# ScalarE's evacuations of projections and transposes placed behind the second half's exponentials of an attention step

## The chip, the cores and the metric

The kernel runs on all 8 cores of one Trainium2 chip. Each core computes 2 of the 16 batches and reads its own copy of the weights; the cores do not talk to each other. The metric is the device time of the slowest core in microseconds, median over runs. A core has TensorE (PE in the rows; PEld is its weight load), VectorE (DVE), ScalarE (ACT), GpSimd (POOL) and SyncE (SP), each with an in-order queue of its own, which meet only through semaphores.

## The reference

One block of a gated cross-attention layer, followed by a mixture of 8 experts with two chosen per token:

```python
def _L0_xattn_ref(x, context, ...):
    scale = DIM_HEAD ** (-0.5)                       # 16 heads of 64
    xn = layer_norm(x, ln_g, ln_b)
    cn = layer_norm(context, cln_g, cln_b)           # 1601 keys
    q = (xn @ Wq).reshape(b, n, HEADS, DIM_HEAD).transpose(0, 2, 1, 3) * scale
    kv = cn @ Wkv
    k, v = (kv[..., :DIM_HEAD], kv[..., DIM_HEAD:])  # one head of keys and values for all
    attn = jax.nn.softmax(jnp.einsum('bhid,bjd->bhij', q, k), axis=-1)
    out = jnp.einsum('bhij,bjd->bhid', attn, v).transpose(0, 2, 1, 3).reshape(b, n, INNER) @ Wo
    ff = xn @ Wff1
    h, gate = (ff[..., :FF_INNER], ff[..., FF_INNER:])
    return out + jax.nn.silu(gate) * h @ Wff2

x = x + jnp.tanh(g_xattn[0]) * _L0_xattn_ref(_layernorm(x), ctx_1024, ...)
# experts: softmax router, top 2 of 8, gelu(x @ w1) @ w2, weighted sum
x = x + jnp.tanh(g_ffn[0]) * _L0_ffn_ref(_layernorm(x), router_w, w1, w2)
```

Shapes: x is 16 x 256 x 128, the context 16 x 1601 x 128, all in float32.

## The kernel before

The queue of every engine is written out by hand, in the same step structure. A core's attention is cut into R = 8 head groups (2 batches of 4 groups, each group 4 heads by 256 queries, which makes 1024 columns), and each group into KT = 13 tiles of 128 keys (the last has 65). That gives NS = 104 steps. A step has two halves of 512 columns. Step s goes through these stages:

- TensorE computes the scores of each half into a PSUM bank (L1377 with the high parts of query and key, L1378 with the low ones). The halves rotate over 3 banks, so the scores of half i wait until half i - 3 has been read: for a first half VectorE has to have subtracted (L1017), for a second half the last exponential (L574) has to be done.
- ScalarE takes the exponentials (`exps(s, half)`): for the first half one into PH in 16 bit (L562) and one in 32 bit back into the bank (L564); for the second half one into PH (L568) and one in 32 bit into P32 (L574).
- The low part of the probabilities is the difference: VectorE computes it for the first half (L1017), GpSimd for the second (L753), and in the last 13 steps VectorE does that too (L1023).
- TensorE weighs the values with them (`weigh`, L1400, L1402, L1404, 24 small matmuls for a step), two steps after the scores.

Beside these steps a table `JOBS` places side work, each job in the step in which TensorE issues it: searches for a maximum of the next group's scores (`max`, L1282, reduced by VectorE at L973), and projections and transposes whose results must be evacuated from PSUM. The jobs take turns on 3 banks (JRING), so TensorE's job n waits until the bank of job n - 3 is free. Of the jobs of step s - 1, ScalarE evacuates in its loop step s those that it has to: 6 query projections (`q`, L1179; high part by ScalarE L469 in two instructions, low part by VectorE L785, which reads the high part), 4 transposes of the second context (`t`, L447), 4 key and value projections (`kv`, L1198; ScalarE L457 and L452, then VectorE L770, which frees the bank), 2 transposes of values (`v`, L463), 2 feed-forward outputs (`ff2`, L1286, L531), 7 transposes of an attention output (`otr`, L1306, L538), and 6 jobs of the router (`zt` L541, `lt` L543, `ltr` L547, `cwt` L549 and two `pick` L552). A `ltr` job also waits on ScalarE for logits that VectorE makes (L1012). In every other step from 88 to 102 ScalarE rounds the weights of an expert in addition (`round_expert`, L600). Behind the loop the expert layers follow, with Gelus (L582 to L593) in the place of the exponentials, expert matmuls at L1425 and L1443, and the remaining jobs in a hand-written order.

VectorE, in its loop step s, first subtracts for step s + 1 (L1017), then reduces one maximum, then serves the other jobs of step s - 1, then the other maxima of step s. SyncE copies the high queries and, once a group's maximum is found, a row of shifts. The loop of ScalarE that the change touches is this:

```python
for s in range(NS + 1):
    for half in range(2):
        if s + 1 < NS:
            exps(s + 1, half)
        else:
            gelus(s + 1 - NS, half)
        for job, n in JOBS[s - 1] if s and half == 0 else []:
            evacuate(job, n)
        if half == 0 and (s - SPLIT_AT) % 2 and SPLIT_AT <= s < SPLIT_AT + 2 * E:
            round_expert(s - SPLIT_AT)
```

Of the kernel before, what the change touches and what calls it, by code (L numbers as in the profile page):

```python
# [163 lines left out]
JOBS = plan()  # L164
# [4 lines left out]
def build(nc, x, ctx_in, ln, gates_in, Wq, Wkv, Wo, Wff1, Wff2, router_wT, w1, w2, out):  # L169
    stack = ExitStack()  # L170
    with stack:
# [202 lines left out]
        with nc.Block() as block:  # L374
# [62 lines left out]
            def _(act):  # L437
# [157 lines left out]
                def round_expert(part):  # L595

                    e, layer = divmod(part, 2)
                    raw, hi = ((w1_raw, w1_hi), (w2_raw, w2_hi))[layer]
                    act.wait_ge(experts_in[layer], 16)
                    nc.scalar.activation(hi[:, e, :], raw[:, e, :], ACT.Identity).then_inc(w_hi_done, 1)  # L600
# [7 lines left out]
# [3 lines that stand above are left out]
                            exps(s + 1, half)  # L611
                        else:
                            gelus(s + 1 - NS, half)
                        for job, n in JOBS[s - 1] if s and half == 0 else []:
                            evacuate(job, n)
                        if half == 0 and (s - SPLIT_AT) % 2 and SPLIT_AT <= s < SPLIT_AT + 2 * E:
                            round_expert(s - SPLIT_AT)
# [934 lines left out]
```

## Time and profile before

| what | value |
|---|---|
| runs of the kernel before | 394.36, 394.76, 396.46 us; median 394.76 us |
| profiled execution | 397.86 us, its span on the slowest core 396.1 us |
| spans of the eight cores | 393.4 to 396.1 us |
| mean granted TensorE clock of a core | 0.987 to 0.995 of full speed |
| TensorE busy | 345.5 us, 87% of the span |
| VectorE busy | 315.4 us, 80% |
| ScalarE busy | 299.9 us, 76% |
| GpSimd busy | 139.8 us, 35% |

The span runs from the first to the last instruction of the slowest core. The score steps lie between about 45 and 335 us of it, the experts behind them. Times of rows are microseconds from the span's start.

### The profile page before, as it was taken

Reading aid. Unit: us, or ns where it says so; the run is one execution under the profiler, and the core shown is the slowest. Engines: PE = TensorE matmul, PEld = TensorE weight load, DVE = VectorE, ACT = ScalarE, POOL = GpSimd, SP = SyncE. Lnnn points to the kernel's source line nnn. Section 1 sums busy time; section 2 is a strip of 40 time slices with the busy share of each in tenths; the row PEclk is TensorE's granted clock in tenths of the full one; section 3 lists DMA queues with packets and bytes.
Section 4 is the critical chain, followed back from the end, with each engine's and each line's share of the span. In section 5 each row is a group of like instructions: output and inputs, shape, how many; then the busy total and the mean of one; then the engine's idle time right before and its main releaser. Section 6 shows DMA issues by size and latency. Waiting matters only on the chain.

```text
span 396.1 us, 9542 instructions; the slowest of 8 cores (393.4 to 396.1 us)
## 1 busy us (share of the span) xinstructions
PE 345.5 (87%) x3802; PEld 275.9 (70%) x3802; DVE 315.4 (80%) x674; ACT 299.9 (76%) x582; POOL 139.8 (35%) x151
## 2 busy tenths in 40 slices
PE   0389787889989998999999999899778789989995
PEld 0355466768877776787887788788656567978894
DVE  3889795688779879986995798797899887686675
ACT  1475756667988897898877889889578979758782
POOL 3206534675658343444434354444331000000000
PEclk9999999999999999999999999999899999999999
DMA  7433392100010021001000100100000000000000
GB/s 160 142 69 109 72 281 74 29 3 2 2 28 1 2 45 29 2 2 29 2 2 2 28 3 2 29 2 2 0 3 2 2 2 2 0 2 0 15 2 14
DMA packets 6585, 11.86 MB, mean 30 GB/s; under 512 B 1290, under 2 KB 4108, under 8 KB 6540
## 3 DMA queue, kind: packets, MB, share of 16 engines
q1 hardware_dynamic: 5196, 6.98, 7.4%
q0 software_dynamic: 1056, 4.19, 3.9%
q8 instruction: 30, 0.49, 0.5%
q10 hardware_dynamic: 288, 0.07, 0.1%
q14 instruction: 15, 0.12, 0.1%
HBM read 8.00 MB, written 0.26 MB: 21 GB/s over the span
## 4 chain that ended last, share of the span: by engine, by line
PE 59%; DVE 17%; ACT 9%; issue 5%; DMA 3%; DVEq 3%; POOL 2%; POOLq 1%; SPq 1%; ACTq 0%
PE PS L1377 11%; PE PS L1282 8%; PE PS L1378 8%; PE PS L1443 5%; PE PS L1425 4%; PE PS L1400 4%; DVE PL L1017 4%; PE PS L1404 3%; PE PS L1402 3%; DVE cm L973 3%; DMA ctx_sb<-ctx_dram 2%; DVE w_lo L959 2%; PE PS L1236 2%; POOL PL L753 2%; PE PS L1314 2%
## 5 line engine op out<-in xcount | busy, mean ns | idle before, releaser
L753 POOL TENSOR_TENSOR PL<-P,PH 128x512 f16<-128x512 f32 (+1 forms) x91 | 106.0, 1165 | 121.7 <-ACT P L574 117.6
L973 DVE TENSOR_REDUCE cm<-PS 128x1 f32<-128x400 f32 x224 | 119.9, 567 | 23.4 <-PE PS L1282 21.3
L1377 PE MATMUL PS<-QH,K 128*128 128x512 f32 (+1 forms) x208 | 97.3, 468 | 17.4 <-DVE PL L1017 12.2
L1400 PE MATMUL PS<-VH,PH 128*128 128x65 f16 (+1 forms) x832 | 89.1, 196 | 6.0 <-POOL PL L753 2.9
L1400 PEld LDWEIGHTS PS<-VH,PH 128*128 128x128 f16 (+1 forms) x832 | 75.0, 98 | 27.4 <-issue 16.8
L1402 PE MATMUL PS<-VL,PH 128*128 128x64 f16 (+1 forms) x832 | 88.0, 194 | 0.0
L1404 PE MATMUL PS<-VH,PL 128*128 128x65 f16 (+1 forms) x832 | 87.7, 194 | 0.0
L568 ACT ACTIVATE PH<-PS 128x512 f16<-128x512 f32 (+1 forms) x104 | 62.4, 600 | 27.5 <-PE PS L1378 26.7
L1378 PE MATMUL PS<-QL,K 128*128 128x512 f32 (+1 forms) x208 | 82.5, 397 | 0.0
L1017 DVE TENSOR_TENSOR PL<-PS,PH 128x512 f16<-128x512 f32 (+1 forms) x104 | 70.8, 681 | 14.6 <-ACT PS L564 14.1
L1404 PEld LDWEIGHTS PS<-VH,PL 128*128 128x128 f16 (+1 forms) x832 | 76.8, 98 | 0.0
L1402 PEld LDWEIGHTS PS<-VL,PH 128*128 128x128 f16 (+1 forms) x832 | 76.8, 99 | 0.0
L562 ACT ACTIVATE PH<-PS 128x512 f16<-128x512 f32 (+1 forms) x104 | 63.6, 612 | 6.6 <-PE PS L1378 6.5
L1282 PE MATMUL PS<-K,QH 128*128 128x400 f32 x224 | 66.8, 359 | 1.8 <-DVE cm L973 0.7
L564 ACT ACTIVATE PS<-PS 128x512 f32<-128x512 f32 (+1 forms) x104 | 64.8, 623 | 0.0
L574 ACT ACTIVATE P<-PS 128x512 f32<-128x512 f32 (+1 forms) x104 | 62.5, 601 | 0.0
L1377 PEld LDWEIGHTS PS<-QH,K 128*128 128x128 f32 (+1 forms) x208 | 38.5, 185 | 28.0 <-DVE PL L1017 16.2
L1282 PEld LDWEIGHTS PS<-K,QH 128*128 128x128 f32 x224 | 42.5, 190 | 17.6 <-DVE cm L973 5.6
L1378 PEld LDWEIGHTS PS<-QL,K 128*128 128x128 f32 (+1 forms) x208 | 38.8, 187 | 2.2 <-issue 0.7
L1443 PE MATMUL PS<-QH,w_hi 128*128 128x256 f32 x64 | 18.9, 295 | 2.6 <-DVE QL L1028 2.1
L1425 PE MATMUL PS<-z_hi,w_hi 128*128 128x256 f32 x64 | 18.9, 296 | 0.6 <-ACT P L585 0.4
L1186 PE MATMUL PS<-ident,ctx_sb 128*128 128x128 f32 x26 | 5.0, 323 | 15.9 <-DVE ctx_sb L836 15.9
(199 smaller groups left out, 530.3 us busy)
## 6 DMA issues: line engine op xcount, KB each, us to landing
w_raw<-w_dram POOLq DMA_DIRECT2D x2, 2048.0 KB, 16.2
QH<-QH SPq DMA_DIRECT2D x8, 256.0 KB, 2.9
K<-K SPq DMA_DIRECT2D x2, 416.0 KB, 3.8
ctx_sb<-ctx_dram SPq DMA_DIRECT2D x3, 256.0 KB, 5.6
ctx_sb<-ctx_dram SPq DMA_DIRECT2D x1, 768.0 KB, 5.9
wq_sb<-Wq_dram SPq DMA_DIRECT2D x1, 512.0 KB, 9.0
w_raw<-Wff_dram SPq DMA_DIRECT2D x1, 512.0 KB, 9.5
wo_sb<-Wo_dram SPq DMA_DIRECT2D x1, 512.0 KB, 10.5
```

The costliest lines, as they stand in the source:

```text
L562: nc.scalar.activation(PH[0:kp, s % PRING, 0:CH], half_bank(s, 0)[0:kp, :], ACT.Exp, scale=SCALE).then_inc(exp_done, 1)
L564: nc.scalar.activation(half_bank(s, 0)[0:kp, :], half_bank(s, 0)[0:kp, :], ACT.Exp, scale=SCALE).then_inc(exp_done, 1)
L574: nc.scalar.activation(P32[0:kp, s % 2, CH:GC], half_bank(s, 1)[0:kp, :], ACT.Exp, scale=SCALE).then_inc(exp_done, 1)
L753: nc.gpsimd.tensor_tensor(PL[0:kp, s % PRING, CH:GC], P32[0:kp, s % 2, CH:GC], PH[0:kp, s % PRING, CH:GC], ALU.subtract).then_inc(lo_rest, 1)
L973: dve.tensor_reduce(cm[:, m // MC, m % MC:m % MC + 1], bank[:, 0:MCHUNKS[m % MC][1]], AX.X, ALU.max).then_inc(free, 1)
L1017: dve.tensor_tensor(PL[0:kp, s % PRING, 0:CH], half_bank(s, 0)[0:kp, :], PH[0:kp, s % PRING, 0:CH], ALU.subtract).then_inc(lo_dve, 1)
L1282: mm = pe.matmul(bank[:, 0:w], QH[:, col:col + P], K1[r // G][:, c0:c0 + w], start=True, stop=True)
L1377: pe.matmul(bank, K1[b][:, ks], QH[:, c0:c0 + CH], start=True, stop=False)
L1378: pe.matmul(bank, K2[b][:, ks], QL[:, c0:c0 + CH], start=False, stop=True).then_inc(scores_done, 1)
L1400: pe.matmul(O[:, half, o0:o0 + DH + 1], hi, VH[0:kp, b, kt, :], start=(kt == 0 and k == 0), stop=False, skip_group_check=True)
L1402: pe.matmul(O[:, half, o0:o0 + DH], hi, VL[0:kp, b, kt, :], start=False, stop=False, skip_group_check=True)
L1404: mm = pe.matmul(O[:, half, o0:o0 + DH + 1], lo, VH[0:kp, b, kt, :], start=False, stop=(kt == KT - 1), skip_group_check=True)
```

## The change

In the loop of ScalarE above, the evacuations of the step's jobs are issued when `half == 1` and no longer when `half == 0`. They then stand behind the two exponentials (or Gelus) of the second half. The rounding of expert weights stays at `half == 0` and so comes ahead of them.

```diff
                             exps(s + 1, half)
                         else:
                             gelus(s + 1 - NS, half)
-                        for job, n in JOBS[s - 1] if s and half == 0 else []:
+                        for job, n in JOBS[s - 1] if s and half == 1 else []:
                             evacuate(job, n)
```

The order of TensorE, VectorE, GpSimd and SyncE is the same in both kernels, and ScalarE has the same 571 rows in both. ScalarE around the projection of the queries of head group 7, before and then with the change (L562 and L564 are the first half's exponentials, L568 and L574 the second half's, L469 the evacuation):

```order
L562 ACTIVATE PH<-PS 128x512
L564 ACTIVATE PS<-PS 128x512
L469 ACTIVATE QH<-PS 64x2x256 x2
L568 ACTIVATE PH<-PS 128x512
L574 ACTIVATE P<-PS 128x512
L562 ACTIVATE PH<-PS 128x512
```

```order
L562 ACTIVATE PH<-PS 128x512
L564 ACTIVATE PS<-PS 128x512
L568 ACTIVATE PH<-PS 128x512
L574 ACTIVATE P<-PS 128x512
L469 ACTIVATE QH<-PS 64x2x256 x2
L562 ACTIVATE PH<-PS 128x512
```

The two instructions of the evacuation have moved behind the second half's exponentials and stand directly before the next step's first half. ScalarE in the step with the transposed output of head group 6 and the first batch's router exponential (L547), before and then with the change:

```order
L564 ACTIVATE PS<-PS 128x512
L538 ACTIVATE OT<-PS 128x512
L547 ACTIVATE rt<-logits 128x2x8
L600 ACTIVATE w_hi<-w_raw 128x512
L568 ACTIVATE PH<-PS 128x512
L574 ACTIVATE P<-PS 128x512
L562 ACTIVATE PH<-PS 128x512
```

```order
L564 ACTIVATE PS<-PS 128x512
L600 ACTIVATE w_hi<-w_raw 128x512
L568 ACTIVATE PH<-PS 128x512
L574 ACTIVATE P<-PS 128x512
L538 ACTIVATE OT<-PS 128x512
L547 ACTIVATE rt<-logits 128x2x8
L562 ACTIVATE PH<-PS 128x512
```

Both jobs have moved behind the exponentials, and the rounding of an expert's weights now precedes them. ScalarE at the end of the loop, where Gelus take the place of exponentials and L552 evacuates routing weights, before and then with the change:

```order
L582 ACTIVATE QH<-PS 128x512
L585 ACTIVATE P<-PS 128x512
L552 ACTIVATE cwB<-PS 128x512
L588 ACTIVATE QH<-PS 128x512
L593 ACTIVATE P<-PS 128x512
L582 ACTIVATE QH<-PS 128x512
```

```order
L582 ACTIVATE QH<-PS 128x512
L585 ACTIVATE P<-PS 128x512
L588 ACTIVATE QH<-PS 128x512
L593 ACTIVATE P<-PS 128x512
L552 ACTIVATE cwB<-PS 128x512
L582 ACTIVATE QH<-PS 128x512
```

L552 has moved behind the second half's two Gelus.

## Rows read from the trace of the kernel before

**Rows 1.** The page, chain that ended last: share of the span by engine.
```profile
PE 59%; DVE 17%; ACT 9%; issue 5%; DMA 3%; DVEq 3%; POOL 2%; POOLq 1%; SPq 1%; ACTq 0%
```

**Rows 2.** Groups of waits: engine, line, whom it waited for: us, times, longest.
```profile
PE PS L1377 <- DVE PL L1017: 12.2, 19, 2.2
...
ACT QH L469 <- PE PS L1179: 6.0, 7, 1.5
...
ACT ffT L531 <- PE PS L1286: 4.1, 2, 2.6
...
PE PS L1377 <- ACT P L574: 2.6, 5, 0.9
```

**Rows 3.** Timeline, ScalarE at query projection 7: start, us, instruction, [idle before, releaser].
```profile
248.58 0.62 ACT L564 ACTIVATE PS<-PS 128x512 f32<-128x512 f32 x1
250.19 1.21 ACT L469 ACTIVATE QH<-PS 64x512 fp32r<-64x512 f32 x2 [0.99 <-PE PS L1179]
...
251.91 0.59 ACT L574 ACTIVATE P<-PS 128x512 f32<-128x512 f32 x1
...
252.86 0.62 ACT L564 ACTIVATE PS<-PS 128x512 f32<-128x512 f32 x1
```

**Rows 4.** Timeline, TensorE at the same place (score matmuls only).
```profile
248.89 0.40 PE L1378 MATMUL PS<-QL,K 128*128 128x512 f32 x1
...
251.67 0.40 PE L1378 MATMUL PS<-QL,K 128*128 128x512 f32 x1
252.56 0.50 PE L1377 MATMUL PS<-QH,K 128*128 128x512 f32 x1 [0.49 <-ACT P L574]
...
254.26 0.50 PE L1377 MATMUL PS<-QH,K 128*128 128x512 f32 x1
```

**Rows 5.** Timeline, VectorE at the same place.
```profile
251.32 1.38 DVE L785 TENSOR_TENSOR QL<-PS,QH 64x512 fp32r<-64x512 f32 x2
253.52 0.69 DVE L1017 TENSOR_TENSOR PL<-PS,PH 128x512 f16<-128x512 f32 x1 [0.82 <-ACT PS L564]
```

**Rows 6.** Timeline, TensorE at the other places.
```profile
113.72 0.50 PE L1377 MATMUL PS<-QH,K 128*128 128x512 f32 x1 [0.48 <-ACT P L574]
...
116.07 0.50 PE L1377 MATMUL PS<-QH,K 128*128 128x512 f32 x1 [0.52 <-DVE PL L1017]
...
132.76 1.13 PE L1198 MATMUL PS<-cnT,wkv_sb 128*128 128x512 f32 x2
...
150.66 0.50 PE L1377 MATMUL PS<-QH,K 128*128 128x512 f32 x1 [0.29 <-ACT P L574]
...
312.18 0.50 PE L1377 MATMUL PS<-QH,K 128*128 128x512 f32 x1 [0.87 <-ACT P L574]
...
313.88 0.50 PE L1377 MATMUL PS<-QH,K 128*128 128x512 f32 x1 [0.22 <-DVE PL L1017]
...
336.76 0.36 PE L1425 MATMUL PS<-z_hi,w_hi 128*128 128x256 f32 x1 [0.16 <-ACT P L593]
```

**Rows 7.** Timeline, VectorE at the other places.
```profile
115.32 0.69 DVE L1017 TENSOR_TENSOR PL<-PS,PH 128x512 f16<-128x512 f32 x1
...
132.02 0.68 DVE L770 TENSOR_TENSOR K<-PS,K 64x512 fp32r<-64x512 f32 x1
...
151.62 0.69 DVE L1017 TENSOR_TENSOR PL<-PS,PH 128x512 f16<-128x512 f32 x1 [0.21 <-ACT PS L564]
...
313.13 0.69 DVE L1017 TENSOR_TENSOR PL<-PS,PH 128x512 f16<-128x512 f32 x1 [0.28 <-ACT PS L564]
```

**Rows 8.** Timeline, ScalarE at the other places.
```profile
130.70 0.69 ACT L457 ACTIVATE cnT<-PS,vscale 64x512 f32<-64x512 f32 x1 [1.17 <-PE PS L1198]
...
310.42 0.22 ACT L547 ACTIVATE rt<-logits 128x16 f32<-128x16 f32 x1 [0.63 <-DVE logits L1012]
...
335.98 0.63 ACT L593 ACTIVATE P<-PS 128x512 f32<-128x512 f32 x1
```

**Rows 9.** Timeline, GpSimd in the step of the first feed-forward output.
```profile
67.39 1.16 POOL L753 TENSOR_TENSOR PL<-P,PH 128x512 f16<-128x512 f32 x1
```

## The prediction

> **What bounds the kernel now.** I read the chain of work that ended last first, then the groups of waits, then the timelines of TensorE, ScalarE and VectorE around each moved instruction. The chain is 59% TensorE [rows 1], so a change on ScalarE is worth only what it takes out of TensorE's idle time. The groups of waits [rows 2] show which idle time hangs on the moved work. Five times a score matmul (L1377) waits for the last second-half exponential (L574), 2.6 us in all; those are places where ScalarE was late. Nineteen times the same matmul waits for VectorE's subtraction (L1017), 12.2 us in all; there VectorE is late, mostly through work of its own. ScalarE itself waits inside its evacuations: 6.0 us in seven waits for the query projections (L469), 4.1 us in two for the feed-forward output (L531). While it waits there, the second half's exponentials stand behind it in the same queue although their scores may be ready. That order is what the change turns round.
>
> A matmul row that follows its predecessor without a wait starts about 0.16 us before the predecessor's modelled end, so a printed idle time of 0.49 costs 0.65 us.
>
> **The change, worked on one step.** No instruction is added or removed, and TensorE's, VectorE's, GpSimd's and SyncE's orders stay. On ScalarE 31 evacuation jobs, in 30 steps of the loop, move behind the two second-half exponentials of the same step. I take the step of query projection 7. Before [rows 3]: the first half's exponentials end at 249.20, ScalarE idles 0.99 us for the projection, evacuates from 250.19 to 251.40, and its second half's exponentials end at 252.50. The scores these read ended at 249.29 [rows 4], so they could have run from 249.3 to 250.4. TensorE's next score matmul that needs their bank starts at 252.56 with 0.49 idle [rows 4]; its predecessor ends at 252.07, so it would start at 251.91: 0.65 us earlier.
>
> After: exponentials 249.3 to 250.4, evacuation 250.4 to 251.65, that is 0.25 us later than before and not a whole 1.1 us later, because the exponentials fill the 0.99 us in which ScalarE idled. The following first half's exponentials start at 251.6 and end at 252.7, where before they ended at 253.48 [rows 3]. Who waits for the evacuation? VectorE's low parts of the queries, one pair of subtractions (L785) from 251.32 to 252.70 [rows 5]. They read the two evacuations one by one; the first is now done at 251.05, the second at 251.65, and VectorE wants them at 251.32 and, half of the pair later, at about 252.0, so it loses nothing. Its next subtraction for the probabilities waited 0.82 us for the first-half exponentials and starts at 253.52 [rows 5]; now it can start at 252.8 and end at 253.5. The next score matmul that needs it stood at 254.26 [rows 4] and is now wanted at 253.6. So VectorE does not take the gain back. I take 0.6 of the 0.65 us, since the queries' bank, freed at 252.70, will now be wanted at about that moment by a search matmul.
>
> **The other places where ScalarE was late**, the remaining four of the five waits [rows 2].
> - Query projection 5: the 2.6 us of the five [rows 2] less the four that have rows of their own (0.49, 0.48, 0.29, 0.87) leave 0.47 for it. Its timeline shows the pattern of projection 7, with VectorE waiting for ScalarE behind the queries. Gain 0.6.
> - Query projection 3: idle 0.48 at 113.72, but the next score matmul, at 116.07, waits 0.52 for VectorE [rows 6], whose subtraction at 115.32 had no idle time before it [rows 7]: VectorE was busy right up to it (it rounds the router's weights there). TensorE arrives earlier and waits longer. Gain 0.
> - Query projection 4: idle 0.29 at 150.66 [rows 6]. The subtraction at 151.62 had been idle only 0.21 [rows 7], so at most 0.2 can be kept. I take 0.1.
> - Transpose of head group 6 with the router's exponential: idle 0.87 at 312.18, and 0.22 more at 313.88 [rows 6]. ScalarE waited 0.63 us for VectorE's logits between them [rows 8]; now the second half's exponentials run in that time. Beyond this point VectorE decides: its subtraction at 313.13 waited for ScalarE [rows 7], with 0.28 of idle time before it and more before the instructions ahead of it. What is removed from ScalarE's path is the 0.63. Gain 0.65.
>
> **Behind the loop** the two evacuations of routing weights (L552) leave the place between the Gelus. The expert matmul at 336.76 waits 0.16 for the Gelu (L593) that ends at 336.61 [rows 6, 8]. With one 0.5 us evacuation less in front, it no longer waits. Gain 0.3, the printed 0.16 and the overlap.
>
> **What the delayed evacuations cost.** The nearest thing to a loss is the key and value projections of batch 1, four of them close together. There VectorE's low keys (L770, 132.02 to 132.70) free the bank, and the next projection on TensorE starts at 132.76 [rows 6, 7], with nothing to spare. The evacuation moves by 1.1 us less what ScalarE idled before it. Before the first ScalarE idled 1.17 us (row 130.70) [rows 8], so that one moves by 0.15; the others follow an exponential that is itself earlier now, and I get 0.1 to 0.2 for each. The sum is about 0.3 us of delay by 142, and it is absorbed in the waits on VectorE and GpSimd that follow, above all the idle time at 150.66. Cost on the end: 0, with 0.3 as its bound if nothing absorbs it, and four times 1.1, that is 4.4, if ScalarE gains no time on the way. The seven transposed outputs, the four transposed contexts and the feed-forward outputs free a bank that TensorE wants three jobs later; the later evacuation still ends before that in each case I followed through the timelines. Cost 0. SyncE's copies of the high queries start up to 0.6 us later, and a whole head group lies between them and their reader. Cost 0.
>
> **Where a stall goes and brings nothing.** The feed-forward outputs show the longest wait, 2.6 us [rows 2], and I count no gain there. GpSimd's subtraction for the second half starts at 67.39 without idle time before it [rows 9]: GpSimd is busy with the statistics of batch 1 at that point, so earlier exponentials wait for it.
>
> A rule speaks against this change. The Trainium skill (PSUM — Partial Sum Buffer, Summary: rules for kernel authors) says to evacuate promptly because PSUM is small. Row 132.76 agrees that a bank can be wanted the moment it is free; by that rule alone each of the four key projections would cost its full delay, the 4.4 us above, and the kernel would be slower. The trace has just this one cluster where it holds.
>
> **Sum.** 0.6 + 0.6 + 0 + 0.1 + 0.65 + 0.3 = 2.25 us less. The profiled execution took 397.86 us (span 396.1, 1.8 around it), so it would take 395.6. The median of the runs shown is 394.76; all the places lie behind the last common DMA and repeat on each core, so the same difference goes off it: 392.5 us, 0.57% less.
>
> **The rivals.**
> - *VectorE takes back what ScalarE gives.* For: it does so at projections 3 and 4, and it ends 12.2 us of TensorE's waits against 2.6. Against: at 253.52 it was itself waiting 0.82 us for ScalarE [rows 5]. If it takes the two 0.6 as well, 1.05 us remain; if the 0.65 goes too, 0.4: 393.7 to 394.4. No change. Chance 0.24.
> - *ScalarE's lead is worth more.* It has some 0.7 us of lead behind each query step, and a part of the nineteen waits on VectorE might have begun as lateness of ScalarE. Another 1 to 1.5 us: 391.0 to 391.5. Against: most of these waits follow the search for a maximum, whose matmuls set VectorE's time. Chance 0.10.
> - *Slower: the banks of the key projections.* VectorE's low keys stand behind high keys that now come 1.1 us later, and TensorE's ring of three banks has nothing free. It decides once ScalarE reaches these steps no earlier than before. Price 4.4, less the 2.25: 2.15 us more, 396.9. For: the row at 132.76. Against: ScalarE's own idle 1.17 in front of the first. Chance 0.07.
> - *It doesn't do what it says.* Excluded for the order, which is fixed by the program text.
>
> **How the numbers follow.** The forecast (gains between 1.4 and 3.0) has 0.59. A difference under 0.5% (2.0 us) is about what a measurement of this kernel can't tell from no change, and the forecast lies just beyond it: four fifths of its chance and all of the second rival's give faster, 0.57; the rest of it and the first rival's give no change, 0.36; slower 0.07. The range takes in the forecast's own, most of the second rival's lower end and the first rival up to 394.4: 391.2 to 394.4.
>
> **What would show it.** Right: the group of score matmuls waiting for L574 shrinks from five to one or none, the wait in front of L469 falls under 2 us in all, and the wait at 116.07 grows by the 0.64 taken ahead of it. Wrong by VectorE: the group of score matmuls waiting for L1017 grows by over 1.5 us. Wrong by the banks: waits in front of L1198 and L1306 on L770 of over 0.5 us each. The second half's exponentials should start within 0.1 us of the end of their scores or of what stands before them, in all of the 30 steps that have such a job. If they do and the time is the same, the place where TensorE waits next is the one I have mis-sized.

## The result and the profile after

The changed kernel takes 391.54 us (median of 7 runs, 389.87 to 392.62), the kernel before beside it 396.02 us (7 runs, 394.19 to 397.43). The ratio is 0.9879, with a 95% interval from 0.9849 to 0.991: 1.2% faster, where 0.57% was forecast. A second comparison on one chip gave 0.9891 (0.9851 to 0.9932). The time lies in the forecast range; the difference is twice as large as forecast. Medians here and below leave out four executions in which the cores of one die showed a lower granted clock and took 3 to 7% longer.

The profiled execution took 392.62 us; its spans are 389.1 to 390.9 us on the eight cores. The page of the changed kernel, the chain that ended last by engine:

```profile
PE 70%; DVE 14%; ACT 5%; issue 3%; DMA 3%; DVEq 2%; POOL 1%; SPq 1%; POOLq 0%
```

Against [rows 1] ScalarE fell from 9% to 5% and TensorE has more of the chain. VectorE's 17% and 14% can't be compared: this page is of core 2, the slowest now, and [rows 1] are of core 4, the slowest before; on core 2 VectorE's share was 14.5% before, so its work, of which nothing moved, has the same part of the chain. From here on all rows, of every kernel, are of core 4. Its groups of waits in the changed kernel (engine, line, whom it waited for: us, times, longest):

```profile
ACT PH L568 <- PE PS L1378: 36.7, 58, 2.8
...
PE PS L1377 <- DVE PL L1017: 12.4, 19, 2.2
...
DVE PL L1017 <- ACT PS L564: 6.2, 12, 0.9
...
ACT QH L469 <- PE PS L1179: 1.8, 1, 1.8
...
PEld PS L1282 <- DVE QL L785: 1.7, 4, 0.4
...
ACT ffT L531 <- PE PS L1286: 1.3, 2, 0.6
PEld PS L1198 <- DVE K L770: 1.2, 2, 0.6
```

The first of these groups in the kernel before:

```profile
ACT PH L568 <- PE PS L1378: 26.7, 38, 2.7
```

Three things are to be seen beside [rows 2]. The five waits of score matmuls for L574 are gone altogether. ScalarE's waits inside its evacuations shrank from 6.0 to 1.8 us (L469) and from 4.1 to 1.3 us (L531), and it waits 10 us more for scores (first row) instead: it stands at the head of its queue with nothing to do. And the waits for VectorE, which the strongest rival saw growing, are what they were, 12.2 and 12.4 us.

The step of query projection 7 in the changed kernel, first ScalarE:

```profile
245.04 0.62 ACT L564 ACTIVATE PS<-PS 128x512 f32<-128x512 f32 x1
245.78 0.60 ACT L568 ACTIVATE PH<-PS 128x512 f16<-128x512 f32 x1
246.27 0.59 ACT L574 ACTIVATE P<-PS 128x512 f32<-128x512 f32 x1
246.75 1.21 ACT L469 ACTIVATE QH<-PS 64x512 fp32r<-64x512 f32 x2
...
248.47 0.59 ACT L564 ACTIVATE PS<-PS 128x512 f32<-128x512 f32 x1
```

and TensorE and VectorE there:

```profile
247.82 0.48 PE L1377 MATMUL PS<-QH,K 128*128 128x512 f32 x1
...
248.37 0.39 PE L1377 MATMUL PS<-QH,K 128*128 128x512 f32 x1
...
248.83 0.83 PE L1282 MATMUL PS<-K,QH 128*128 128x400 f32 x2
...
250.24 0.48 PE L1377 MATMUL PS<-QH,K 128*128 128x512 f32 x1
```

```profile
247.78 1.38 DVE L785 TENSOR_TENSOR QL<-PS,QH 64x512 fp32r<-64x512 f32 x2
249.19 0.69 DVE L1017 TENSOR_TENSOR PL<-PS,PH 128x512 f16<-128x512 f32 x1
```

The 0.99 us in front of the evacuation [rows 3], the 0.49 us in front of the score matmul [rows 4] and VectorE's 0.82 us behind the low queries [rows 5] have gone. The search matmuls' pair takes 0.83 us instead of 0.52, because its second one waits for the bank that L785 frees: that is the part of the 0.65 us that is not kept.

Where the time went is read from stages. Each line below is the time from the start of one score matmul (L1377) to that of a later one, in us, median of the eight cores. "21-23" is from the second-half scores of step 21 to those of step 23; the first line starts at the weight load of the second half's first L1400 of step 7. For the kernel before it is the time, for the others the difference from it. The columns behind the first two are the kernels of the experiments; again is a second execution of the changed kernel, norm+b is norm_on_before.

```
stage          before changed again q_only all_but_q cast45 cast19 first_e ltr_only kv_early norm_first norm+b
 7-11 ff.        7.73  +0.77 +0.78   0.00   +0.77    0.00  +0.77   0.00    0.00    +0.77    0.00     0.00
21-23 proj. 3    6.35  -1.10 -1.11  -1.01    0.00   -0.64  -1.12  -1.10    0.00    -1.10   -1.10     0.00
23-26 transp.    8.24  -0.43 -0.42  +0.01   -0.43   +0.01  -0.45  -0.41   +0.01    -0.41   -0.43    +0.01
26-30 keys      10.83  -0.02 -0.02   0.00   -0.02    0.00  -0.02  -0.03    0.00    -0.26   -0.02     0.00
30-34 keys      11.54  -0.30 -0.28  +0.01   -0.30   +0.01  -0.29  -0.28   +0.01    +0.01   -0.29    +0.01
34-37 proj. 4   10.06  -0.64 -0.64  -0.62    0.00    0.00  -0.64  -0.64    0.00    -0.62   -0.64     0.00
43-49 proj. 5   15.37  -0.48 -0.49  -0.46    0.00    0.00  -0.49  -0.48    0.00    -0.49   -0.49     0.00
73-76 proj. 7    8.69  -0.52 -0.53  -0.53   -0.01   -0.01  -0.52  -0.53   -0.02    -0.53   -0.53    -0.01
76-86 norm      25.09  -0.19 -0.18  +0.06   -0.19   +0.08  -0.17  -0.18   +0.08    -0.18   -1.44    -1.08
86-91 clock     16.00  -0.24 -0.15  +0.42   -1.70   -1.35  -0.99  -1.70   -1.70    -1.70   -1.26    -1.28
91-95            9.62  +0.25 +0.39  +0.01   +0.39   +0.40  +0.39  +0.40   +0.41    +0.39   +0.06    +0.03
95-98 router     9.07  -1.14 -1.13   0.00   -1.14    0.00  -1.14  -1.13   -0.79    -1.13   -1.14     0.00
103-L1443        8.04  -0.20 -0.19   0.00   -0.20    0.00  -0.19  -0.20    0.00    -0.19   -0.19     0.00
```

The stages left out behind step 13 differ by 0.1 us at most. Between steps 11 and 13 a score matmul waits 1.0 to 1.6 us for a DMA of shifts on every core in the profiled executions of the kernel before, the changed kernel and again, and in none of the ten others, which are 1.3 us shorter by that stage alone. The kernel before and the changed one have it alike, so it is no part of the change; why it comes and goes is not shown, and it makes whole times of experiments poor evidence beside the first two. Nor is the stage 86-91, whose time goes with the clock (below), nor 91-95, which has the opposite sign where 86-91 is shorter. The rest of the changed kernel's column adds up to -4.25 us (+0.77 and -5.02), beside 4.5 us between the medians.

### The profile page after: what moved, and what is told of

The parts are those of the page before. It is cut to its first block, busy times and chain, and to the rows that moved or that the text cites. A ratio compares the mean times of both kernels' runs of the same rounds, so it can differ in the third digit from the quotient of the medians.

```text
span 390.9 us, 9542 instructions; the slowest of 8 cores (389.1 to 390.9 us)
## 1 busy us (share of the span) xinstructions
PE 347.1 (89%) x3802; PEld 278.2 (71%) x3802; DVE 309.3 (79%) x674; ACT 301.1 (77%) x582; POOL 139.4 (36%) x151
## 4 chain that ended last, share of the span: by engine, by line
PE 70%; DVE 14%; ACT 5%; issue 3%; DMA 3%; DVEq 2%; POOL 1%; SPq 1%; POOLq 0%
PE PS L1377 13%; PE PS L1378 10%; PE PS L1282 9%; PE PS L1400 5%; PE PS L1425 5%; PE PS L1443 5%; PE PS L1404 5%; PE PS L1402 5%; DVE PL L1017 3%; DVE cm L973 3%; PE PS L1236 2%; PE PS L1314 2%; DMA ctx_sb<-ctx_dram 2%; PE PS L1179 1%; POOL PL L753 1%
## 5 line engine op out<-in xcount | busy, mean ns | idle before, releaser
L753 POOL TENSOR_TENSOR PL<-P,PH 128x512 f16<-128x512 f32 (+1 forms) x91 | 105.7, 1162 | 119.0 <-ACT P L574 117.5
L973 DVE TENSOR_REDUCE cm<-PS 128x1 f32<-128x400 f32 x224 | 120.0, 568 | 29.4 <-PE PS L1282 27.6
L1377 PE MATMUL PS<-QH,K 128*128 128x512 f32 (+1 forms) x208 | 97.6, 469 | 13.6 <-DVE PL L1017 11.1
L1400 PEld LDWEIGHTS PS<-VH,PH 128*128 128x128 f16 (+1 forms) x832 | 75.8, 98 | 25.9 <-issue 16.7
L1400 PE MATMUL PS<-VH,PH 128*128 128x65 f16 (+1 forms) x832 | 89.9, 197 | 4.5 <-DVE PL L1023 3.2
L568 ACT ACTIVATE PH<-PS 128x512 f16<-128x512 f32 (+1 forms) x104 | 62.1, 597 | 38.5 <-PE PS L1378 37.2
L1378 PE MATMUL PS<-QL,K 128*128 128x512 f32 (+1 forms) x208 | 83.2, 400 | 0.0
L1017 DVE TENSOR_TENSOR PL<-PS,PH 128x512 f16<-128x512 f32 (+1 forms) x104 | 70.8, 681 | 8.3 <-ACT PS L564 7.7
L1282 PE MATMUL PS<-K,QH 128*128 128x400 f32 x224 | 67.6, 361 | 1.9 <-DVE cm L973 0.7
L562 ACT ACTIVATE PH<-PS 128x512 f16<-128x512 f32 (+1 forms) x104 | 62.7, 603 | 7.4 <-PE PS L1378 7.1
L564 ACT ACTIVATE PS<-PS 128x512 f32<-128x512 f32 (+1 forms) x104 | 63.7, 612 | 0.0
L574 ACT ACTIVATE P<-PS 128x512 f32<-128x512 f32 (+1 forms) x104 | 61.8, 594 | 0.0
L1377 PEld LDWEIGHTS PS<-QH,K 128*128 128x128 f32 (+1 forms) x208 | 38.9, 187 | 21.9 <-DVE PL L1017 14.6
L1378 PEld LDWEIGHTS PS<-QL,K 128*128 128x128 f32 (+1 forms) x208 | 39.3, 189 | 2.5 <-issue 0.9
L1443 PE MATMUL PS<-QH,w_lo 128*128 128x256 f32 x64 | 18.1, 282 | 0.0
```

Of the source, the lines that this page charges most:

```text
L562: nc.scalar.activation(PH[0:kp, s % PRING, 0:CH], half_bank(s, 0)[0:kp, :], ACT.Exp, scale=SCALE).then_inc(exp_done, 1)
L564: nc.scalar.activation(half_bank(s, 0)[0:kp, :], half_bank(s, 0)[0:kp, :], ACT.Exp, scale=SCALE).then_inc(exp_done, 1)
L568: nc.scalar.activation(PH[0:kp, s % PRING, CH:GC], half_bank(s, 1)[0:kp, :], ACT.Exp, scale=SCALE).then_inc(exp_done, 1)
L753: nc.gpsimd.tensor_tensor(PL[0:kp, s % PRING, CH:GC], P32[0:kp, s % 2, CH:GC], PH[0:kp, s % PRING, CH:GC], ALU.subtract).then_inc(lo_rest, 1)
L973: dve.tensor_reduce(cm[:, m // MC, m % MC:m % MC + 1], bank[:, 0:MCHUNKS[m % MC][1]], AX.X, ALU.max).then_inc(free, 1)
L1017: dve.tensor_tensor(PL[0:kp, s % PRING, 0:CH], half_bank(s, 0)[0:kp, :], PH[0:kp, s % PRING, 0:CH], ALU.subtract).then_inc(lo_dve, 1)
```

## The experiments

Each edit changes one to four lines of the program text. The runs of one kernel spread by some 3 us, as much as most experiments are worth; so each is read by its stages, which repeat to 0.03 us except 86-95 (and 11-13, as said above).

**Query projections alone, and all but them.** The change split in two, so that the halves can be added up. In q_only the queries' evacuations stand behind the second half and the rest stay between the halves; all_but_q is the reverse, with `!=`.

```diff
-                        for job, n in JOBS[s - 1] if s and half == 0 else []:
+                        for job, n in [x for x in JOBS[s - 1] if half == (x[0][0] == "q")] if s else []:
```

> Only the six evacuations of query projections stand behind the second half's exponentials; the other 25 jobs stay between the halves. Counted from the first row of scores of one step to that of another, against the kernel before. Theory A (ScalarE lets TensorE go earlier, and in addition GpSimd's subtractions move in time, so that VectorE's short SBUF-only instructions either run beside one, at 1.1 us, or free of one, at 0.2 us): steps 21 to 23 lose the same 1.10 us as in the changed kernel, since the router's rounding (1.15 us) no longer meets GpSimd's subtraction, and steps 43 to 49 and 73 to 76 lose 0.5 each; the step of the router's exponential (95 to 98) and the Gelus stay as before. Sum 2.1 to 2.6 us less. Theory B (only ScalarE's lateness counts, VectorE's rounding costs what it cost): steps 21 to 23 lose nothing, 43 to 49 and 73 to 76 lose 0.5 to 0.6 each, sum 1.2.

> All evacuations but those of the query projections stand behind the second half's exponentials. Theory A: steps 95 to 98 lose 1.14 us and the stretch behind step 103 loses 0.2, as in the changed kernel; steps 43 to 49 and 73 to 76 stay; steps 21 to 23 stay or nearly so, because the second half's exponentials of step 21 are again behind the queries and GpSimd's subtraction meets the rounding again (1.15 us). Sum 1.3 to 2 us less than before. Theory B gives the same sum for this kernel within 0.3 us, but then the two partial kernels add up to 3.3 us at most and not to the 5.1 us that the changed kernel gained behind step 13.

Measured: 394.06 us and 394.76 us, beside 395.05 for the kernel before. The stages add up: the gains at projections 3, 4, 5 and 7 come with the queries (2.62 us), those at the transposes, the keys, the router and the Gelus with the rest (2.09, and 0.19 in steps 76 to 86), and so does the loss of 0.77 in steps 7 to 11, in which the second feed-forward output is evacuated ([rows 9] are of the first). The gain at projection 3, forecast as nothing, is the largest of the queries'.

**What projection 3 gained.** There VectorE had been busy up to its subtraction [rows 7], so the forecast held that it could not be earlier. VectorE of the kernel before at that place:

```profile
112.48 1.38 DVE L785 TENSOR_TENSOR QL<-PS,QH 64x512 fp32r<-64x512 f32 x2
113.78 1.15 DVE L963 CAST rw_hi<-rwT 128x8 fp32r<-128x8 f32 x1
```

and GpSimd:

```profile
113.75 1.16 POOL L753 TENSOR_TENSOR PL<-P,PH 128x512 f16<-128x512 f32 x1 [2.12 <-ACT P L574]
```

The same instructions of the changed kernel, VectorE's and then GpSimd's:

```profile
111.89 1.38 DVE L785 TENSOR_TENSOR QL<-PS,QH 64x512 fp32r<-64x512 f32 x2
113.18 0.15 DVE L963 CAST rw_hi<-rwT 128x8 fp32r<-128x8 f32 x1
```

```profile
111.04 1.16 POOL L753 TENSOR_TENSOR PL<-P,PH 128x512 f16<-128x512 f32 x1 [0.94 <-ACT P L574]
```

A cast of 128 x 8 elements takes 0.15 us. In the kernel before it takes 1.15: it starts 0.03 us behind GpSimd's subtraction (113.75 to 114.91) and ends 0.02 us behind it. In the changed kernel the second half's exponentials are earlier, so the subtraction is over by 112.20, before VectorE comes. The busy time was a wait. Two runs moved the cast and nothing else: to step 45 in the kernel before, and to step 19 in the changed one.

```diff
-                    if s == 20:
+                    if s == 45:
                         round_router()
```

> The kernel before, with VectorE's rounding of the router's weights (1.15 us, the first of two short instructions) in step 45 and no longer in step 20. Nothing else changes. In step 45 GpSimd is idle when VectorE comes to it. Theory A (it was stretched because GpSimd's subtraction ran beside it): the rounding takes 0.16 us there, and steps 21 to 23 lose 0.66 us, the wait for VectorE's subtraction; steps 43 to 49 stay. Theory B (1.15 us is what this instruction takes): it takes 1.15 us again in step 45, and steps 21 to 23 still lose 0.66.

> The changed kernel, with the rounding of the router's weights in step 19 and no longer in step 20. There GpSimd's subtraction starts at the same moment as VectorE's rounding. Theory A (the two exclude each other): the rounding takes about 1.0 us, until the subtraction ends, where it took 0.16 us in step 20 of the changed kernel. Theory B (its time depends on something else, such as the bytes or ScalarE): 0.16 us again. The total is the same within 0.3 us by both, since VectorE had idle time in step 19.

Measured: 397.02 and 391.12 us, one execution each; the kernel before beside them took 395.05. The whole time of before_cast45 doesn't show its gain, only the stage does. The cast in before_cast45:

```profile
178.11 0.16 DVE L963 CAST rw_hi<-rwT 128x8 fp32r<-128x8 f32 x1
```

and in after_cast19:

```profile
106.27 1.16 DVE L963 CAST rw_hi<-rwT 128x8 fp32r<-128x8 f32 x1
```

In the kernel before, with ScalarE's order untouched, taking the cast out of the subtraction's way makes the stage 0.64 us shorter; the other 0.46 of the 1.10 us is, by difference, ScalarE's. In the changed kernel at step 19 the cast is caught again (1.16 us, beside a subtraction from 106.24 to 107.40), yet no stage is longer than in the changed kernel: VectorE has that much slack there. So the exclusion sets the instruction's duration, and the place decides whether it costs anything.

The Trainium skill (SBUF — State Buffer, Who interferes with whom) has VectorE and GpSimd share a pair of SBUF ports under an exclusive lock, taken by VectorE's copies, casts and tensor-scalar operations in their faster modes and by its instructions with two SBUF inputs; whoever comes second waits in full. By that rule the traces agree: every instruction seen stretched beside the subtraction (L963 and L1076 casts, L892 tensor-scalar, L793, L904, L907 and L959 with two SBUF inputs) is of these kinds. The smallest of them end 0.01 to 0.03 us behind it; the casts of 16x512 (L1076) end 0.28 us behind it. L973, L1017 and L785, which read PSUM, keep their 0.57, 0.68 and 1.38 us for each row.

**The first head group, and the router alone.** In first_early the change holds behind step 13 only, so that both feed-forward outputs and the query projection of the first head group are evacuated between the halves as before; in ltr_only it holds for one step, that of the transposed output and the router's exponential.

```diff
-                        for job, n in JOBS[s - 1] if s and half == 0 else []:
+                        for job, n in [x for x in JOBS[s - 1] if half == (s > KT)] if s else []:
```

For ltr_only the condition is `half == (s == 94)`.

> As the changed kernel, but the three evacuation jobs of the first head group (steps up to 13) stay between the halves. In the changed kernel the stretch from the weighing of step 7 to the scores of step 11 became 0.77 us longer, and VectorE's short instruction of the group's shift (L793) takes 1.0 us there, beside GpSimd's subtraction, where it took 0.23. Theory A: with these three jobs in the old place GpSimd is late again, the instruction takes 0.2 us and the stretch is the old 7.73 us; all else is as in the changed kernel, so 0.8 us less than that. Theory B (the stretch is longer because the feed-forward output frees its bank later): the same 0.77 us come back, but L793 keeps its 1.0 us.

> Only the two jobs of one step, the transposed output of head group 6 and the router's exponential, are moved; all others stay as before. The changed kernel lost 1.14 us from step 95 to 98, and I had counted 0.65, the 0.63 us that ScalarE waited in this step. Theory A (ScalarE also came to this step earlier, having saved time in the steps of the two router jobs ahead): alone it brings only 0.65 to 0.8 us. Theory B (the 1.14 us belong to this step alone, because the rounding of an expert's weights also moves ahead of the two jobs and VectorE stops waiting 0.86 us for it): the whole 1.1 us.

Measured: 391.42 and 393.06 us. The loss of 0.77 is gone in first_early and all gains behind it stay; since q_only doesn't have the loss either, the queries are not its cause. VectorE in the changed kernel where the loss arises, at the end of the search for the next group's maximum:

```profile
80.79 0.99 DVE L793 SCALAR_TENSOR_TENSOR mx<-mx,lift 128x8 f32<-128x8 f32 x1
...
82.00 0.65 DVE L1017 TENSOR_TENSOR PL<-PS,PH 128x512 f16<-128x512 f32 x1
```

GpSimd of the changed kernel behind the second feed-forward output and then at this place, and the scores of steps 10 and 11 on TensorE:

```profile
78.16 1.16 POOL L753 TENSOR_TENSOR PL<-P,PH 128x512 f16<-128x512 f32 x1
...
80.61 1.15 POOL L753 TENSOR_TENSOR PL<-P,PH 128x512 f16<-128x512 f32 x1
```

```profile
78.45 0.48 PE L1377 MATMUL PS<-QH,K 128*128 128x512 f32 x1
...
82.70 0.50 PE L1377 MATMUL PS<-QH,K 128*128 128x512 f32 x1 [1.48 <-DVE PL L1017]
```

The same rows of the kernel before:

```profile
80.08 1.16 POOL L753 TENSOR_TENSOR PL<-P,PH 128x512 f16<-128x512 f32 x1 [0.49 <-ACT P L574]
...
82.52 1.15 POOL L753 TENSOR_TENSOR PL<-P,PH 128x512 f16<-128x512 f32 x1
```

```profile
80.01 0.48 PE L1377 MATMUL PS<-QH,K 128*128 128x512 f32 x1
...
83.50 0.51 PE L1377 MATMUL PS<-QH,K 128*128 128x512 f32 x1 [0.72 <-DVE PL L1017]
```

VectorE's instruction (L793) in the kernel before, and in first_early:

```profile
82.36 0.23 DVE L793 SCALAR_TENSOR_TENSOR mx<-mx,lift 128x8 f32<-128x8 f32 x1
```

```profile
78.94 0.23 DVE L793 SCALAR_TENSOR_TENSOR mx<-mx,lift 128x8 f32<-128x8 f32 x1
```

It is the same exclusion with the sign turned. Behind the second feed-forward output GpSimd waited 0.49 us for the exponentials in the kernel before; with the change they are no longer late. To compare two kernels their rows have to be counted from a common point, here the scores of step 10 (80.01 and 78.45). From there GpSimd's last subtraction starts at 2.51 us before and at 2.16 in the changed kernel, while L793 comes at 2.35 and 2.34. Before, it is 0.16 us ahead of the subtraction and free; with GpSimd's lead of 0.35 us it comes 0.18 us behind it and is held up, VectorE's next subtraction (L1017) stands behind it, and the scores of step 11 wait 1.48 us for that instead of 0.72. The first feed-forward output has no part in it: GpSimd's two subtractions ahead of those at 80.08 and 78.16 start at the same time behind the scores of step 8 in both kernels, within 0.01 us. That it is the second output is read from these rows; no run moved it alone.

The router's step gives 0.79 us when the change is made there alone, and 1.14 with the jobs before it: 0.35 is lead carried over from the steps before.

**The keys early.** The four key and value projections are evacuated between the halves, as before, and everything else behind them (`half == (x[0][0] != "kv")`).

> As the changed kernel, but the four key and value projections are evacuated between the halves, as before. My prediction: the later evacuation delays TensorE's next two projections by about 0.2 us each, so if that were all, steps 26 to 34 would be up to 0.4 us faster than in the changed kernel. Theory A (GpSimd and VectorE exclude each other): with the exponentials behind the projections GpSimd's subtractions of steps 28 and 29 run beside VectorE's two copies (L1076) again, these take 1.15 and 0.9 us and no longer 0.4, and steps 26 to 34 are as in the kernel before, that is 0.3 us slower than in the changed one.

Measured: 392.79 us. TensorE in the changed kernel waits twice for these banks, where it did not before:

```profile
130.63 1.12 PE L1198 MATMUL PS<-cnT,wkv_sb 128*128 128x512 f32 x2 [0.22 <-DVE K L770]
...
139.87 0.49 PE L1198 MATMUL PS<-cnT,wkv_sb 128*128 128x128 f32 x2 [0.23 <-DVE K L770]
```

In kv_early both waits are gone:

```profile
126.93 1.13 PE L1198 MATMUL PS<-cnT,wkv_sb 128*128 128x512 f32 x2
...
136.23 0.49 PE L1198 MATMUL PS<-cnT,wkv_sb 128*128 128x128 f32 x2
```

But VectorE's casts (L1076) in this stretch, 0.41 and 0.40 us in the changed kernel, take as long again as in the kernel before:

```profile
127.49 1.15 DVE L1076 CAST pick<-acc 16x512 fp32r<-16x512 f32 x1
...
130.96 0.94 DVE L1076 CAST pick<-ff_sb 16x512 fp32r<-16x512 f32 x1
```

The casts came out as theory A has it, but not the stage: steps 26 to 34 are 0.32 us shorter than before with the change and 0.25 with kv_early, a difference of 0.07 and not 0.3. Later banks and released casts nearly cancel; neither shows in the difference unless the stage is cut in two.

**Out of GpSimd's way on purpose.** A score matmul of step 86 waits 2.0 us for VectorE in both kernels; only that of step 89, 2.2 us, waits longer. VectorE of the changed kernel just before it:

```profile
275.44 1.17 DVE L892 TENSOR_SCALAR zvar<-zmv 128x2 f32<-128x2 f32 x1
...
277.24 0.69 DVE L1017 TENSOR_TENSOR PL<-PS,PH 128x512 f16<-128x512 f32 x1
```

GpSimd's subtraction runs from 275.43 to 276.58. In norm_first the short instructions of the router's norm in steps 83 to 85 stand ahead of one reduction (L973) instead of behind the last, with first_early's edit beside it; norm_on_before has this edit alone, on the kernel before; after_again and norm_again are the changed kernel and norm_first once more, on one chip.

```diff
-                    last = s % KT == KT - 1
+                    last, ahead = s % KT == KT - 1, 83 <= s < 86
...
-                    for job, n in maxes[:1] + before + maxes[1:first]:
-                        evacuate(job, n)
+                    for k, (job, n) in enumerate(maxes[:1] + before + maxes[1:first]):
+                        (ahead and k == 2 and beside(s), evacuate(job, n))
...
-                    beside(s)
+                    ahead or beside(s)
```

> As first_early, and in steps 83 to 85 VectorE does its short instructions of the token norm ahead of the third search for a maximum and not behind it, so that they miss GpSimd's subtractions (in the kernels so far L892 and L907 take 1.17 and 1.09 us there where they take 0.17 free of them). Theory A: L892 takes 0.17 us, TensorE's wait of 2.2 us ahead of the scores of step 86 shrinks by about 1 us, and the low granted clock that follows that wait on most cores is shorter or gone; steps 76 to 91 lose 1 to 2.5 us against the changed kernel, and the time is 1.8 to 3 us below it. Theory B (these instructions take their time wherever they stand): the wait only moves, and the kernel is where first_early is.

> The changed kernel once more, beside the kernel before on the same chip. Theory A (the change as its stages were read: -5.1 us behind the first feed-forward step with the clock's share, about -4.9 without it, +0.8 in the step of the first feed-forward output): 4.0 to 4.5 us less than before, a ratio of 0.988 to 0.990. Rival B (a part of the difference of the first comparison was the chip's or the session's): 2 to 3 us less, 0.992 to 0.995, near the forecast of 0.9943.

> The kernel of norm_first once more (the change for all steps behind the first head group, and VectorE's short instructions of the norm of steps 83 to 85 ahead of a reduction instead of behind it), beside the changed kernel on the same chip. Theory A (VectorE's short instructions wait for GpSimd's subtraction, and both edits take such waits away): 1.5 to 2.2 us less than the changed kernel: 0.8 for the first head group, 1.25 less the 0.1 to 0.4 lost again up to step 95 for the norm. Rival B (the two were on different chips or at different times, and there is no difference in the whole time): the same as the changed kernel within 0.7 us.

> The kernel before with only the norm's short instructions of steps 83 to 85 moved ahead of one reduction; ScalarE's order is that of the kernel before. Theory A (the exclusion of VectorE and GpSimd costs time by itself, whatever ScalarE's order is): steps 76 to 86 about 1.2 us shorter, the 1.17 us instruction of the norm takes 0.17, the wait of 2.2 us on TensorE in front of the scores of step 86 is about 1 us, and the whole is 0.7 to 1.3 us less than before. Rival B (the instructions' times depend on where ScalarE's lead puts GpSimd, and with the old order the moved ones meet the subtraction of another half): the stage is unchanged within 0.2 us, and another short instruction of VectorE shows about 1.1 us.

Measured: norm_first 390.22 us (median of 6), ratio 0.9817 (0.9792 to 0.9843). On one chip: the changed kernel 392.36 us (5 runs), 0.9891 (0.9851 to 0.9932); norm_again 390.37 us (6 runs), 0.9824 (0.979 to 0.9857), 2.0 us less than the changed kernel by the medians and 2.7 by the ratios; norm_on_before 395.46 us (12 runs), 0.9963 (0.9939 to 0.9987), the kernel before 397.31 (16 runs). VectorE in norm_first:

```profile
270.57 0.17 DVE L892 TENSOR_SCALAR zvar<-zmv 128x2 f32<-128x2 f32 x1
...
271.38 0.57 DVE L973 TENSOR_REDUCE cm<-PS 128x1 f32<-128x400 f32 x1
271.87 0.68 DVE L1017 TENSOR_TENSOR PL<-PS,PH 128x512 f16<-128x512 f32 x1
```

The 1.17 us are 0.17, and the subtraction of GpSimd falls beside L973, which reads PSUM and is not hindered. The stage 76-86 is 1.08 us shorter on the kernel before and 1.25 beyond the change's own 0.19 with it: the exclusion costs time under either order of ScalarE, and the gain adds to that of the change. The whole times alone are no proof of it, since the profiled executions of these kernels differ by 1.3 us in steps 11 to 13 too.

**The clock at that wait.** TensorE behind the wait, in the changed kernel and then in norm_first (the second half's score matmul of step 86 and the one with the low parts):

```profile
277.99 0.71 PE L1377 MATMUL PS<-QH,K 128*128 128x512 f32 x1 [2.01 <-DVE PL L1017]
278.50 0.63 PE L1378 MATMUL PS<-QL,K 128*128 128x512 f32 x1
```

```profile
272.60 0.50 PE L1377 MATMUL PS<-QH,K 128*128 128x512 f32 x1 [0.74 <-DVE PL L1017]
272.94 0.40 PE L1378 MATMUL PS<-QL,K 128*128 128x512 f32 x1
```

Windows of the changed kernel there (stretch: us, busy time of PE, PEld, DVE, ACT, POOL, then PEclk):

```profile
275.30:277.90 2.60, 0.68 (x23) 0.56 (x19) 2.30 (x7) 1.03 (x3) 1.15 (x1) 1.00 0.00 0
277.90:280.00 2.10, 2.01 (x5) 1.72 (x6) 1.50 (x5) 0.83 (x2) 0.00 (x0) 0.55 0.00 0
280.00:282.00 2.00, 2.00 (x27) 1.46 (x26) 1.84 (x5) 1.34 (x3) 1.16 (x1) 0.62 0.00 0
282.00:284.00 2.00, 1.69 (x11) 1.31 (x11) 1.95 (x6) 0.89 (x2) 0.00 (x0) 1.00 0.00 0
```

The granted clock fell from full (2.4 GHz) to 0.55 in the stretch behind the wait, most of which thus ran at the lower level (1.2 GHz); TensorE had been busy 0.68 of the 2.60 us before. The same matmul (L1378) takes 0.63 us instead of 0.40. The drop does not come on every core or in every execution: over the ten profiled executions without the norm edit, steps 86 to 91 took 15.4 to 16.7 us on 40 of 80 cores and 14.3 to 15.0 on the others, and cores of one execution fall on both sides; the 40 are exactly the cores whose clock fell within 2 us of the wait's end. In the three with the edit, where the wait is 0.7 to 0.9 us, it fell there on none of 24 cores, and all took 14.0 to 14.9. So the 1.7 us by which other columns differ in that stage are the clock's. That the shorter wait is what spares the cores is likely and not shown for good: the eight cores of ltr_only were spared too, with the wait of 2.0 us. And it doesn't spare all: the wait of 2.2 us at step 89 stays, and on 20 of the 24 cores the clock fell behind that one, which made the stage 14.7 to 14.9 us instead of 14.0.

## Why the prediction was right and wrong

The direction and the mechanism on ScalarE held: its waits went from inside the evacuations to the head of its queue, and the waits of score matmuls for L574 are gone. The size did not: steps that the forecast had at nothing or too low bring 3.05 us more than it counted, and 1.07 us go the other way. What it left out is above all that GpSimd's subtraction holds up VectorE's short instructions. That the time lies in the range all the same is in part luck: the kernel before had a median of 394.76 us in the three runs that the forecast starts from and of 396.02 in all seven, and 4.25 off the former would have been 390.5, outside. Step by step, in the order of its sum:

- *Projection 7, 0.6; projection 5, 0.6.* Measured 0.52 and 0.48. The bank of the queries, which was named as the reason to take 0.6 of 0.65, took 0.1 more than allowed for.
- *Projection 3, 0.* Measured 1.10; this step failed. Row 115.32 of [rows 7] was read as "VectorE was busy right up to it", and it was, but 1.0 us of that was the cast held up by GpSimd, whose start hangs on the exponentials that the change moves. The wait at 116.07 was to grow by 0.64 us, which the forecast named as a sign of being right; it is gone.
- *Projection 4, 0.1.* Measured 0.64, by the same error: besides ScalarE's 0.29 of idle time [rows 6], L793 there takes 0.75 us where it took 1.07.
- *Router step, 0.65.* Measured 1.14. Made alone it gives 0.79, 0.14 over the term; 0.35 is lead from the router jobs before it, of which the forecast spoke for the query steps only.
- *Behind the loop, 0.3.* Measured 0.20.
- *Keys, cost 0, bound 0.3.* The two waits on banks came as worked out (0.22 and 0.23 us, where 0.1 to 0.2 was estimated), but the stage is 0.30 us shorter, since the two casts in it lost 0.74 and 0.54 us of waiting. That VectorE's work there would be unchanged was wrong.
- *Transposes, cost 0.* They bring 0.43 us. This comes with the other jobs, not with the queries; in the traces GpSimd, late behind late exponentials, is what TensorE no longer waits for (0.28 us before, for L753). No run took that wait apart from the rest.
- *Feed-forward outputs, no gain.* No gain, as forecast, but a loss of 0.77 us by L793. The forecast read GpSimd behind the first output only, at 67.39 [rows 9], where it has work of its own; behind the second it waited 0.49 us for the exponentials (80.08), and its lead from there makes the loss. The forecast looked for a cost among banks only.
- *Sum.* 2.25 was forecast; 5.02 less 0.77 is 4.25. Of the 2 us missed, 1.10 is projection 3, 0.54 projection 4, 0.49 the router, 0.43 the transposes, 0.30 the keys and 0.19 steps 76 to 86, whose cause is open; against them stand 0.77 of loss and 0.3 at projections 5 and 7 and the Gelus.

Of the rivals, "VectorE takes back" is out: its group of waits is 12.4 us for 12.2, where 1.5 us more was its sign. "ScalarE's lead is worth more" came nearest in size, but its reason is a small part (0.35 in the router step). "Slower by the banks" had its waits in the right place, 0.45 us in all against a price of 4.4: ScalarE reached the steps early enough. By the rule of the Trainium skill (PSUM — Partial Sum Buffer, Summary: rules for kernel authors) to evacuate promptly, the loss would have been these 4.4; the two rows of 0.22 and 0.23 us decide against it here.

## What to carry to other kernels

In an in-order queue, put work whose input may be late behind work whose input is ready; the late work then loses only what the other takes beyond its own wait. Before an engine's busy time is taken as fixed, compare the duration of its short instructions with the same form elsewhere: one that takes far longer than elsewhere and ends with, or shortly behind, another engine's instruction may have been waiting, and moving it tells. And whatever moves GpSimd's work moves which of VectorE's small instructions it holds up, so the sign of the effect at each place is found only by laying the two timelines over each other.

## What was not expected of the hardware

- VectorE's short instructions on SBUF data took 0.15 to 0.41 us free and 0.75 to 1.17 us beside GpSimd's 1.16 us subtraction; the smallest ended 0.01 to 0.03 us behind it, the casts of 16x512 0.28 us. Their rows show it as busy time and not as a wait.
- One such instruction (0.17 against 1.17 us) in front of a full TensorE was worth 1.1 to 1.25 us of its own stage. On 40 of 80 cores the 2 us of idle time on TensorE were followed by a lower granted clock, and the stage behind took 15.4 to 16.7 us there, for 14.3 to 15.0 on the others.
